# A cross-attention block on eight cores: separate instruction orders for VectorE and ScalarE, a seventh value buffer, casts of the feed-forward weights on ScalarE, and table loads set by hand

## The chip, the cores and the metric

The kernel runs on the 8 cores of one Trainium2 chip. Each core computes 256 of the 2048 output rows and talks to no other core. The time of a run is the device time of the slowest core in microseconds (us). A core has five engines with an instruction queue each: TensorE (PE in the rows; its weight loads are PEld), VectorE (DVE), ScalarE (ACT), GpSimd (POOL) and SyncE (SP), which here issues all DMAs. Engines wait for each other through semaphores alone, and each works through its own queue in order.

## The reference

```python
x = _attn(_ln(x, g1, b1), _ln(x, g1, b1), Wq1, Wk1, Wv1, Wo1, bo1) + x   # keys: the 2048 tokens
x = _attn(_ln(x, g2, b2), context, Wq2, Wk2, Wv2, Wo2, bo2) + x          # keys: 1601 context tokens
x = _geglu_ff(_ln(x, g3, b3), Wp, bp, Wf, bf) + x                        # a * gelu(gate), 256 -> 2*1024 -> 256
```

x is 2048x256, the context 1601x192, both attentions have 16 heads of 64, everything is float32. Layer norm, softmax and the exact gelu are the usual ones.

## The kernel before

Matrix products that need it are done in two parts: a value is cast to the matmul's format (`hi`), what the cast lost is subtracted (`lo`), and products of both are summed. So most operands pass through a cast and a subtraction.

The work is 16 units, 8 for each attention layer, a unit being a pair of heads. A unit goes over its keys in tiles of 128: 16 tiles in units 0 to 7 and 13 in units 8 to 15. For each tile TensorE makes `scores` (L660, L666), ScalarE takes the exponential into one of 4 buffers `probs` (L872), GpSimd adds it into `sums` (L633; of the last unit of a layer the last 3 tiles are left out), and TensorE multiplies with the values into `attn_out` (L680, the job "pv", which takes all tiles waiting). While unit u runs, the jobs that prepare unit u+1 are put between the tiles by the table `PLACES`, one string for each tile:

- q, k0 to k3: queries, and keys in four chunks (L758, L734). ScalarE casts the result (L914, L909), VectorE subtracts (L1064), SyncE copies the low half.
- m0 to m7: the largest score of each query. TensorE writes two products into `max_scores`, a ring of 3 banks (L697), VectorE reduces each (L1001). A chunk's two maxes need that chunk of keys whole. After m7 VectorE forms `query_max` (L1005), TensorE turns it ("row", L762), ScalarE negates it, and a DMA places it for the next unit's scores.
- v: two key tiles of a value quarter (two units' values; L747), which ScalarE copies to `v_sb` (L921). `v_sb` holds two quarters. wk and wv: the split of the next weights on VectorE (L986, L988). sum and y: the denominators and the output projection of the unit before (L776, L784), with a reciprocal and a product on VectorE (L1069, L1072).
- ff0 to ff11: cast and subtraction of the feed-forward weights, in pieces of 128x512, both on VectorE (L986, L988), all in unit 15; their load ("lff") is issued in unit 14.

Three stretches lie outside the units: the start (layer norm of all tokens, transposes "turn", `xn_hi` and `xn_lo`, the first keys, values and maxes), the change of layers before unit 8 (last sum and y, layer norm, value quarters 4 and 5, q and maxes of unit 8), and the end (sum, y, layer norm, the feed-forward layer). In these `schedule()` gives one list of jobs:

```python
steps = [Step([job]) for job in start]
...
jobs = [("sum", u - 1), *fill[:4], ("y", u - 1), ("stats", 1), ("std", 1), *fill[4:6],
        ("norm", 1), *fill[6:8], ("ln", 1), *fill[8:9], ("q", u), *fill[9:10]]
```

and every engine goes over the same list and does its own part of each job. In units the order is also the same for all engines.

## Time and profile before

| | us |
|---|---|
| median of 3 runs (584.8 to 588.21) | 585.22 |
| the profiled execution | 585.63 |
| its span, from first to last instruction, on the slowest core (core 1) | 583.5 |
| spans of the 8 cores | 579.6 to 583.5 |
| TensorE busy | 535.9 (92%) |
| VectorE busy | 383.6 (66%) |
| ScalarE busy | 294.2 (50%) |
| GpSimd busy | 291.0 (50%) |

The profiled execution took 2.1 us more than its span, and 0.4 us more than the median. The rows below are of that execution, on core 1. Times in rows are us from the span's start; "x4" is the number of instructions merged in one row; what stands in brackets is the idle time of the engine just before the row and what ended it. Start and end of a matmul are modelled, so a row of matmuls can hide a short wait in its own length.

### The profile page before, as it was taken

To read this page: it belongs to the slowest core of one execution; us is meant where nothing else is said; L and a number is where in the kernel's file an instruction comes from. 1 tells how busy PE (TensorE), PEld (TensorE's weight loads), DVE (VectorE), ACT (ScalarE), POOL (GpSimd) and SP (SyncE) were. 2 spreads that over 40 slices of the span, in tenths; PEclk is the share of its full clock that TensorE was granted. 3 is DMA by queue.
4 is the path that set the end of the run, shared out by engine and by line. 5 is a ranking of instruction groups with operands and counts; after the bars stand their busy time and mean duration, and the time that the engine had idled before them with its cause. 6 is when DMAs were issued, how large, how long until landed. Compare 5 with 4: busy or idle time off the path is not lost.

```text
span 583.5 us, 9636 instructions; the slowest of 8 cores (579.6 to 583.5 us)
## 1 busy us (share of the span) xinstructions
PE 535.9 (92%) x3550; PEld 424.8 (73%) x3550; DVE 383.6 (66%) x671; ACT 294.2 (50%) x558; POOL 291.0 (50%) x228
## 2 busy tenths in 40 slices
PE   0577999999999999999999989999999999997768
PEld 0457777787778778787776876778787888775467
DVE  4966463767656675765866358597666857589854
ACT  1523646456465554646463636646465555643331
POOL 5330346654746557374876005675655555676400
PEclk9879999999999999999999989999999999998959
DMA  7511310204021130302120103113021201170000
GB/s 207 157 36 37 90 39 18 74 10 110 2 61 39 41 79 3 85 15 73 46 53 16 34 12 75 38 47 88 17 70 30 69 24 44 38 245 11 1 0 19
DMA packets 21052, 31.40 MB, mean 54 GB/s; under 512 B 3085, under 2 KB 13454, under 8 KB 20750
## 3 DMA queue, kind: packets, MB, share of 16 engines
q1 hardware_dynamic: 21006, 30.79, 20.3%
q8 instruction: 29, 0.48, 0.3%
q14 instruction: 17, 0.14, 0.1%
HBM read 15.53 MB, written 0.26 MB: 27 GB/s over the span
## 4 chain that ended last, share of the span: by engine, by line
PE 84%; DVE 8%; ACT 3%; DMA 2%; issue 2%; SPq 0%; DVEq 0%; ACTq 0%
PE attn_out L680 17%; PE work L734 12%; PE work L747 11%; PE max_scores L697 11%; PE scores L660 10%; PE scores L666 9%; DMA v_sb<-x 2%; PE work L784 2%; PE scores L747 2%; PE max_scores L846 2%; PE work L758 2%; DVE k_both L1064 1%; ACT k_both L909 1%; PE work L776 1%; DVE xn_lo L988 1%
## 5 line engine op out<-in xcount | busy, mean ns | idle before, releaser
L633 POOL TENSOR_TENSOR sums<-sums,probs 128x512 f32<-128x512 f32 (+1 forms) x194 | 251.0, 1294 | 115.1 <-ACT probs L872 107.9
L872 ACT ACTIVATE probs<-scores 128x512 f32<-128x512 f32 (+1 forms) x232 | 136.2, 599 | 128.7 <-PE scores L666 109.7
L1001 DVE TENSOR_REDUCE part_max<-max_scores 128x1 f32<-128x512 f32 (+2 forms) x256 | 148.1, 628 | 42.0 <-PE max_scores L697 39.0
L660 PE MATMUL scores<-q_hi,k_both 128*128 128x256 f32 (+1 forms) x464 | 132.1, 308 | 0.4 <-ACT probs L872 0.4
L666 PE MATMUL scores<-q_lo,k_one 65*128 65x256 f32 (+1 forms) x464 | 121.3, 284 | 0.4 <-DMA q_lo<-max_rows 0.3
L680 PE MATMUL attn_out<-probs,v_sb 128*64 128x256 f32 (+1 forms) x928 | 121.0, 390 | 0.0
L1064 DVE TENSOR_TENSOR k_both<-work,k_both 64x512 fp32r<-64x512 f32 (+2 forms) x122 | 76.6, 628 | 63.4 <-ACT k_both L909 62.1
L660 PEld LDWEIGHTS scores<-q_hi,k_both 128*128 128x128 f32 (+1 forms) x464 | 87.7, 189 | 28.5 <-issue 19.2
L697 PE MATMUL max_scores<-k_both,q_hi 128*128 128x512 f32 (+2 forms) x256 | 81.5, 396 | 10.3 <-DVE k_both L1064 7.2
L666 PEld LDWEIGHTS scores<-q_lo,k_one 65*128 65x128 f32 (+1 forms) x464 | 88.0, 190 | 2.9 <-issue 0.5
L680 PEld LDWEIGHTS attn_out<-probs,v_sb 128*64 128x64 f32 (+1 forms) x928 | 59.6, 137 | 39.9 <-issue 11.7
L633 POOL TENSOR_TENSOR sums<-probs 128x512 f32<-128x512 f32 x16 | 20.8, 1302 | 122.3 <-ACT probs L872 119.0
L909 ACT CAST k_both<-work 64x512 fp32r<-64x512 f32 (+2 forms) x122 | 65.0, 533 | 31.5 <-PE work L734 29.6
L697 PEld LDWEIGHTS max_scores<-k_both,q_hi 128*128 128x128 f32 x256 | 41.4, 192 | 25.3 <-DVE part_max L1001 8.2
L921 ACT COPY v_sb<-work 128x512 f32<-128x512 f32 (+1 forms) x51 | 29.2, 575 | 42.9 <-PE work L747 42.8
L747 PE MATMUL work<-w_v_parts,xn_hi 128*128 128x256 f32 x232 | 41.7, 281 | 0.0
L734 PE MATMUL work<-xn_hi,w_k 128*128 128x512 f32 x116 | 37.4, 405 | 0.0
L747 PEld LDWEIGHTS work<-w_v_parts,xn_hi 128*128 128x128 f32 x232 | 34.5, 189 | 0.9
L1069 DVE RECIPROCAL sum_recip<-work 128x256 f32<-128x256 f32 x14 | 24.5, 1749 | 3.3 <-PE work L776 3.3
L1078 DVE TENSOR_TENSOR x_own<-x_own,work 128x512 f32<-128x512 f32 x14 | 9.6, 686 | 25.7 <-PE work L784 25.7
L1064 DVE TENSOR_TENSOR q_lo<-work,q_hi 64x256 fp32r<-64x256 f32 x30 | 12.6, 421 | 18.1 <-ACT q_hi L914 17.7
L734 PEld LDWEIGHTS work<-xn_hi,w_k 128*128 128x128 f32 x116 | 21.4, 189 | 4.3
(136 smaller groups left out, 660.8 us busy)
## 6 DMA issues: line engine op xcount, KB each, us to landing
k_one<-k_both SPq DMA_DIRECT2D x64, 128.0 KB, 2.3
k_one<-k_both SPq DMA_DIRECT2D x48, 100.0 KB, 2.2
w_qk<-wqk SPq DMA_DIRECT2D x16, 256.0 KB, 3.0
v_sb<-x SPq DMA_DIRECT2D x4, 512.0 KB, 9.7
w_v<-wv SPq DMA_DIRECT2D x8, 256.0 KB, 3.1
w_o<-wo SPq DMA_DIRECT2D x16, 128.0 KB, 2.1
v_sb<-wp SPq DMA_DIRECT2D x1, 2048.0 KB, 10.5
k_one<-k_both SPq DMA_DIRECT2D x16, 100.5 KB, 2.2
```

Source lines behind the costliest of these rows:

```text
L633: nc.gpsimd.tensor_tensor(acc, probs[0:rows, (g - 1) % RING, :] if t == 1 else acc, probs[0:rows, g % RING, :], ALU.add).then_inc(sums_add ...
L660: nc.tensor.matmul(dst, k_both[b][a][:, cut], q_hi[b][a][:, :], start=True, stop=False)
L666: last = nc.tensor.matmul(dst, k_one[b][a][:, cut], q_lo[b][:, a, :], start=False, stop=True)
L680: last = nc.tensor.matmul(out_bank[a * HALF:(a + 1) * HALF, 0:QUERIES], v_sb[0:m, Q % 2, t, col:col + HALF], probs[0:m, g % RING, a * QUER ...
L697: nc.tensor.matmul(max_banks[n % 3][:, 0:width], q_hi[T % 2][a][:, i * P:(i + 1) * P], k_both[T % 2][a][:, start:start + width], start=Tru ...
L734: last = nc.tensor.matmul(work[:, 0:width], w_k[0:rows, part, :], src[0:rows, start:start + width], start=(n == 0), stop=(n == len(terms) ...
L747: last = nc.tensor.matmul(work[0:m, (t % 2) * QUARTER:(t % 2 + 1) * QUARTER], src[0:rows, t * P:t * P + m], w_v_parts[Q % 2][0:rows, part, :],
L872: nc.scalar.activation(probs[0:m, g % RING, :], score_banks[g % 2][0:m, :], ACT.Exp, scale=SCALE).then_inc(probs_ready, 1)
L909: last = nc.scalar.copy(k_both[T % 2][a][rows, start:start + width], work[rows, 0:width])
L921: nc.scalar.copy(v_sb[0:m, Q % 2, 2 * n:2 * n + tiles, :], work[0:m, 0:tiles * QUARTER].rearrange("p (t n) -> p t n", n=QUARTER)).then_inc ...
L1001: nc.vector.tensor_reduce(part_max[:, a * Q_TILES + i, j:j + 1], max_banks[n % 3][:, 0:width], AX.X, ALU.max).then_inc(max_taken, 1)
L1064: last = nc.vector.tensor_tensor(lo, work_of(job)[rows, 0:width], hi.bitcast(FP32), ALU.subtract)
```

## The change

There are seven parts.

1. Between the units each engine may have an order of its own: `Step` gets `vector` and `scalar` beside `jobs`, and a table `BETWEEN` has, for the start, the change of layers and the end, one string each for TensorE (with GpSimd and SyncE), VectorE and ScalarE.
2. TensorE's own order there is another one too, and so are the places in most units.
3. `values` are spread otherwise. Quarter 6 goes to a new buffer `v_late`, which lies in the memory of `xn_lo`, dead after layer 0. So quarter 6 is begun at the change of layers (3 of its 7 jobs) and ends in units 8 and 9; quarter 7 lies in units 10 to 13. Before, quarter 6 lay in units 10 and 11 and quarter 7 in units 12 and 13. The number of value jobs is the same.
4. The feed-forward weights are loaded in unit 12 instead of 14, into the half of `v_sb` that quarter 5 leaves.
5. Their cast goes from VectorE to ScalarE (the subtraction stays on VectorE), and pieces 0 to 3 go from unit 15 to unit 14.
6. ScalarE runs a one-column activation ("table") at three places between units, so that the table of exp or gelu is loaded there: among the transposes of the start, after v.5.2 at the change of layers, and at the end before the square root.
7. In units 14 and 15 sum, y, the maxes and pv have other places, as in the other units.

```diff
-    def __init__(self, jobs, tile=None, copy_out=None):
+    def __init__(self, jobs, tile=None, copy_out=None, vector=None, scalar=None):
         self.jobs, self.tile, self.copy_out = jobs, tile, copy_out
+        self.vector = jobs if vector is None else vector
+        self.scalar = jobs if scalar is None else scalar
...
+BETWEEN = {
+    "start": (
...
+        "token_stats.0 token_stats.1 token_norm.0 token_stats.2 wv.0 token_norm.1 split.0.0 token_stats.3 "
...
+    "end": (
+        "sum y ln.2",
+        "sum y stats.2 norm.2 ln.2",
+        "table.2 std.2 ln.2",
+    ),
+}
...
+def stretch(name, u, copy_out=None):
+    jobs, vector, scalar = (between(words, u) for words in BETWEEN[name])
+    head = Step([], copy_out=copy_out, vector=vector, scalar=scalar)
+    return [head] + [Step([job], vector=(), scalar=()) for job in jobs]
...
+        token_memory = ExitStack()
+        xn_lo = sb("xn_lo", [P, DIM_TILES, TOKENS], FP32R, token_memory)
+        token_memory.close()
+        v_late = sb("v_late", [P, TOKEN_TILES, QUARTER])
...
+        def values_of(Q):
+            return v_late if Q == LATE else v_sb[:, Q % 2 if Q < LATE else 0, :, :]
...
-                        sp.wait_ge(values_used, FIRST_TILE[UNITS - 2])
+                        sp.wait_ge(values_used, FIRST_TILE[PAIRS + 2 * PER_QUARTER])
...
+                if kind == "table":
+                    nc.scalar.activation(preloaded[:, :], eps_col[:, :], (ACT.Exp, ACT.Exp, ACT.Gelu)[job[1]])
+                    return
...
+                if kind == "ff":
...
+                    raw, hi, _ = ff_piece(k)
+                    nc.scalar.copy(hi, raw).then_inc(ff_hi_ready, 1)
+                    return
...
-                    split(raw, hi, lo, ff_hi_ready, ff_weights_ready, k)
+                    raw, hi, lo = ff_piece(job[1])
+                    dve.wait_ge(ff_hi_ready, job[1] + 1)
+                    nc.vector.tensor_tensor(lo, raw, hi.bitcast(FP32), ALU.subtract).then_inc(ff_weights_ready, 1)
...
             for step in STEPS:
-                for job in step.jobs:
+                for job in step.vector:
                     job_part(job)
```

The order on VectorE in the start, before: from the statistics of token group 2 on (`v_sb` holds the tokens here; L977 normalises a group, L1094 casts it, L986 and L988 split the key weights).

```order
L967 BN_STATS stats<-v_sb 128x6 x4
L970 BN_AGGR moments<-stats 128x2 x4
L974 RECIPROCAL rstd<-std 128x4
L977 TENSOR_SCALAR v_sb<-v_sb,moments,rstd 128x256 x4
L1093 COPY xq_t<-probs 128x256
L1094 CAST xn_hi<-probs 128x512
L1093 COPY xq_t<-probs 128x256
L1094 CAST xn_hi<-probs 128x512
L986 CAST w_k<-w_qk 128x256
L988 TENSOR_TENSOR w_k<-w_qk,w_k 128x256
L967 BN_STATS stats<-v_sb 128x6 x4
L970 BN_AGGR moments<-stats 128x2 x4
```

The same place now:

```order
L1073 BN_STATS stats<-v_sb 128x6 x4
L1076 BN_AGGR moments<-stats 128x2 x4
L1092 CAST w_v_parts<-w_v 128x512
L1094 TENSOR_TENSOR w_v_parts<-w_v,w_v_parts 128x512
L1080 RECIPROCAL rstd<-std 128x4
L1083 TENSOR_SCALAR v_sb<-v_sb,moments,rstd 128x256 x4
L1187 COPY xq_t<-probs 128x256
L1188 CAST xn_hi<-probs 128x512
L1073 BN_STATS stats<-v_sb 128x6 x4
L1076 BN_AGGR moments<-stats 128x2 x4
L1187 COPY xq_t<-probs 128x256
L1188 CAST xn_hi<-probs 128x512
```

The split of the value weights (L1092, L1094 with `w_v_parts`), which stood ahead of the statistics of group 1, now stands ahead of the normalisation of group 1, and the statistics of group 3 have gone ahead of the second cast and the split of the key weights.

The order on TensorE in the start, before: from the first four max products on (L697), with key chunks (L734, six matmuls) and value jobs (L747, twelve).

```order
L697 MATMUL max_scores<-k_both,q_hi 128x512 x4
L734 MATMUL scores<-xn_hi,w_k 128x512 x2
L734 MATMUL scores<-xn_lo,w_k 128x512 x2
L734 MATMUL scores<-xn_hi,w_k 128x512 x2
L697 MATMUL max_scores<-k_both,q_hi 128x512 x2
L747 MATMUL scores<-w_v_parts,xn_hi 128x256 x2
L747 MATMUL scores<-w_v_parts,xn_lo 128x256 x2
L747 MATMUL scores<-w_v_parts,xn_hi 128x256 x4
L747 MATMUL scores<-w_v_parts,xn_lo 128x256 x2
L747 MATMUL scores<-w_v_parts,xn_hi 128x256 x2
L697 MATMUL max_scores<-k_both,q_hi 128x512 x2
L734 MATMUL work<-xn_hi,w_k 128x512 x2
```

The same place now:

```order
L781 MATMUL max_scores<-k_both,q_hi 128x512 x4
L818 MATMUL scores<-xn_hi,w_k 128x512 x2
L818 MATMUL scores<-xn_lo,w_k 128x512 x2
L818 MATMUL scores<-xn_hi,w_k 128x512 x2
L831 MATMUL scores<-w_v_parts,xn_hi 128x256 x2
L831 MATMUL scores<-w_v_parts,xn_lo 128x256 x2
L831 MATMUL scores<-w_v_parts,xn_hi 128x256 x4
L831 MATMUL scores<-w_v_parts,xn_lo 128x256 x2
L831 MATMUL scores<-w_v_parts,xn_hi 128x256 x2
L818 MATMUL work<-xn_hi,w_k 128x512 x2
L818 MATMUL work<-xn_lo,w_k 128x512 x2
L818 MATMUL work<-xn_hi,w_k 128x512 x2
```

Behind key chunk 1 there was nothing ahead of its first max products; now a value job and key chunk 2 stand there.

The order on VectorE from the maxes in unit 14 to the first feed-forward piece, before; three more pairs like the last one follow, then a reciprocal.

```order
L1001 TENSOR_REDUCE part_max<-max_scores 128x1 x12
L1005 TENSOR_REDUCE query_max<-part_max 128x4
L1069 RECIPROCAL sum_recip<-work 128x256
L1072 TENSOR_TENSOR o_norm<-o_raw,sum_recip 128x256
L1078 TENSOR_TENSOR x_own<-x_own,work 128x512
L986 CAST xn_hi<-v_sb 128x512
L988 TENSOR_TENSOR xn_lo<-v_sb,xn_hi 128x512
```

The same place now, up to the y of unit 14:

```order
L1107 TENSOR_REDUCE part_max<-max_scores 128x1 x8
L1131 TENSOR_TENSOR xn_lo<-v_sb,xn_hi 128x512
L1107 TENSOR_REDUCE part_max<-max_scores 128x1 x2
L1131 TENSOR_TENSOR xn_lo<-v_sb,xn_hi 128x512
L1107 TENSOR_REDUCE part_max<-max_scores 128x1 x2
L1131 TENSOR_TENSOR xn_lo<-v_sb,xn_hi 128x512
L1107 TENSOR_REDUCE part_max<-max_scores 128x1 x2
L1111 TENSOR_REDUCE query_max<-part_max 128x4
L1163 RECIPROCAL sum_recip<-work 128x256
L1166 TENSOR_TENSOR o_norm<-o_raw,sum_recip 128x256
L1131 TENSOR_TENSOR xn_lo<-v_sb,xn_hi 128x512
L1172 TENSOR_TENSOR x_own<-x_own,work 128x512
```

Four subtractions of feed-forward pieces (L1131) now stand between the maxes of unit 14 and behind its o_norm, and the casts are gone from VectorE.

## Rows read from the trace of the kernel before

**Rows 1.** The page's first lines: span; busy time, share and instructions of TensorE.
```profile
span 583.5 us, 9636 instructions; the slowest of 8 cores (579.6 to 583.5 us)
...
PE 535.9 (92%) x3550; PEld 424.8 (73%) x3550; DVE 383.6 (66%) x671; ACT 294.2 (50%) x558; POOL 291.0 (50%) x228
```

**Rows 2.** Windows (start:end, length, busy time by engine, granted TensorE clock, DMA).
```profile
30.45:60.75 30.30, 23.61 (x131) 20.20 (x132) 18.10 (x32) 8.20 (x15) 5.23 (x4) 0.89 0.15 33
...
231.84:265.71 33.87, 33.87 (x232) 26.80 (x230) 20.71 (x32) 18.27 (x35) 19.24 (x16) 1.00 0.19 44
...
317.88:347.33 29.45, 26.17 (x177) 22.50 (x174) 14.44 (x30) 11.80 (x23) 0.00 (x0) 0.96 0.07 23
...
501.48:525.35 23.87, 23.79 (x159) 17.90 (x158) 17.20 (x30) 13.70 (x28) 16.07 (x13) 1.00 0.58 173
525.35:546.90 21.55, 18.29 (x122) 12.89 (x122) 20.82 (x23) 7.83 (x15) 14.50 (x11) 0.92 0.02 7
546.90:561.28 14.38, 5.83 (x31) 3.48 (x27) 9.20 (x19) 4.66 (x8) 0.00 (x0) 0.71 0.00 1
```

**Rows 3.** TensorE's waits: who was waited for, us in total, times, longest.
```profile
PE max_scores L697 <- DVE k_both L1064: 7.2, 4, 2.7
```

**Rows 4.** Timeline of VectorE, the opening (start, us, what, idle before).
```profile
6.54 0.80 DVE L986 CAST w_v_parts<-w_v 128x512 fp32r<-128x512 f32 x1
7.37 0.69 DVE L988 TENSOR_TENSOR w_v_parts<-w_v,w_v_parts 128x512 fp32r<-128x512 f32 x1
...
19.02 1.38 DVE L988 TENSOR_TENSOR w_k<-w_qk,w_k 128x256 fp32r<-128x256 f32 x1
```

**Rows 5.** Timeline of TensorE, the opening.
```profile
37.48 1.18 PE L697 MATMUL max_scores<-k_both,q_hi 128*128 128x512 f32 x2 [2.69 <-DVE k_both L1064]
...
45.72 0.73 PE L697 MATMUL max_scores<-k_both,q_hi 128*128 128x512 f32 x2 [2.69 <-DVE k_both L1064]
...
52.43 0.73 PE L697 MATMUL max_scores<-k_both,q_hi 128*128 128x512 f32 x2 [1.26 <-DVE k_both L1064]
```

**Rows 6.** Timeline of ScalarE: first exp of each layer, and the end.
```profile
61.55 1.28 ACT L872 ACT_TABLE_LOAD   x1
62.85 0.60 ACT L872 ACTIVATE probs<-scores 128x512 f32<-128x512 f32 x1
...
347.96 1.28 ACT L872 ACT_TABLE_LOAD   x1
...
555.95 0.30 ACT L857 ACTIVATE std<-moments,eps_col 128x2 f32<-128x2 f32 x1 [7.15 <-DVE moments L970]
```

**Rows 7.** The chain that ended last: a value job of each layer.
```profile
46.45 1.44 PE work L747 x12
...
337.01 1.18 PE work L747 x10
```

**Rows 8.** Timeline of TensorE, between the layers and in unit 8.
```profile
344.21 0.27 PE L762 MATMUL scores<-ident,query_max 128*4 128x128 f32 x1 [1.30 <-DVE query_max L1005]
...
351.97 0.45 PE L734 MATMUL work<-ctx_hi,w_k 128*128 128x400 f32 x1 [1.36 <-DVE k_both L1064]
...
364.09 1.61 PE L697 MATMUL max_scores<-k_both,q_hi 128*128 128x402 f32 x4
```

**Rows 9.** Timeline of VectorE, units 14 and 15 and the end.
```profile
515.53 5.10 DVE L1001 TENSOR_REDUCE part_max<-max_scores 128x1 f32<-128x400 f32 x10 [0.36 <-PE max_scores L697]
...
527.34 0.69 DVE L988 TENSOR_TENSOR xn_lo<-v_sb,xn_hi 128x512 fp32r<-128x512 f32 x1
...
530.53 1.65 DVE L988 TENSOR_TENSOR xn_lo<-v_sb,xn_hi 128x512 fp32r<-128x512 f32 x1
...
550.08 1.75 DVE L1069 RECIPROCAL sum_recip<-scores 128x256 f32<-128x256 f32 x1
```

**Rows 10.** Timeline of TensorE, unit 15 and the last sum.
```profile
535.03 1.21 PE L784 MATMUL work<-w_o,o_norm 128*128 128x256 f32 x4 [2.08 <-issue]
...
548.21 0.60 PE L776 MATMUL scores<-sums,ones 128*64 128x256 f32 x4
```

More of the change, by code:

```diff
@@ L138 @@
         "ctx0",
[L139 to L140 removed]
+        "ctx1 pv",
+        "v3 y wo",
     )
@@ L298, in schedule @@
[L298 to L301 removed]
+            steps += stretch("change", u, u - 1)
         for t, jobs in enumerate(unit_jobs(u)):
             steps.append(Step(jobs, (u, t), u - 1 if t == 0 and u not in (0, PAIRS) else None))
[L304 removed]
@@ L305, in schedule @@
[L305 to L307 removed]
+    return steps + stretch("end", UNITS, UNITS - 1)
 WORK = ("turn", "ctx", "k", "q", "v", "row", "sum", "y", "ln")
```

286 lines of the change are left out of this document (153 added, 133 removed), and 26 rows, old and new, of tables (BETWEEN, VALUES).

## The prediction

> **What bounds the kernel now.** I read the page's busy times first. TensorE is busy for 535.9 of 583.5 us [rows 1], and no other engine for more than 384, so what can be won is the 47.6 us in which TensorE stands, and the time in which its clock is low. The windows then say where that is. In the middle of a layer there is nothing to win: unit 5 (231.84 to 265.71) is busy for 33.87 of 33.87 us at a granted clock of 1.00 [rows 2]. The losses lie in four stretches [rows 2]: the second half of the start (30.45 to 60.75: 6.7 us idle, clock 0.89), the change of layers (317.88 to 347.33: 3.3 us idle, clock 0.96), unit 15 (3.3 us idle, clock 0.92) and the chain behind the last sum (8.6 us idle of 14.38). What lies ahead of the first of them waits for the tokens, whose load and first normalisation stand as before. The waits and the timelines name what TensorE waits for in each stretch, and the orders of both kernels say whether that still stands in front of it. The sum is made against the profiled execution's 585.63 us (2.1 more than its span, 0.4 above the median).
>
> **The start.** The view of waits puts 7.2 us on max products that wait for VectorE's `k_both` [rows 3]. Three of these four waits, 2.69, 2.69 and 1.26 us, are the 6.6 us of the second half [rows 5]. The reader is to see that each has the same form: a key chunk is done, ScalarE casts it, VectorE subtracts, and TensorE, whose next order is that chunk's maxes, stands. In the new order a value job and a key chunk stand between key chunk 1 and its maxes, and three to four jobs behind the later ones. A value job of layer 0 is 12 matmuls and takes 1.44 us [rows 7]; a chunk is six matmuls of twice the width, so about as long. So 2.8 us or more stand against a wait of 2.69, and twice that where the clock is low. I take all three waits as gone: **-6.6**.
>
> The wait at 37.48 also comes ahead of a stretch at half clock: two max products there take 1.18 us, and two at 45.72 take 0.73 [rows 5]. The mean clock of 0.89 says that 22% of the 30.3 us, 6.7 us, ran at 1.2 GHz, which cost up to 3.3. With the wait gone the work from the first maxes on is unbroken, and the clock should rise some microseconds earlier: I take **-1.0**, bounds 0 and -2.
>
> Against this, three things. The split of the value weights (0.80 and 0.69 us [rows 4]) lay in a gap in which VectorE waits for tokens. Now it stands behind the statistics of group 2 and ahead of normalisation 1, so that everything behind is up to 1.5 us later. The split of the key weights stays slow where GpSimd works (its subtraction took 1.38 [rows 4]), and the table load (1.28 [rows 6]) now stands on ScalarE among the transposes, ahead of the last three, whose results are needed later. Followed through the orders, the first max products start some 0.9 us later: **+0.9**, bounds 0 and +1.9. Last, m6 and m7 now stand together ahead of the row, with one value job behind them, where VectorE needs four reductions (0.51 each for the narrower ones of layer 1 [rows 9]): **+0.5** for a wait there, bounds 0 and +1.3. And the first exp of layer 0 loses its table load of 1.28, of which 0.3 reaches TensorE as far as I can follow it: **-0.3**, bounds 0 and -0.7. Together **-6.5**, from -4.0 to -7.9.
>
> **The change of layers.** It holds 3.3 us of idle time [rows 2], 1.30 of it before the row [rows 8], and the clock of 0.96 means 2.4 us at half rate, a loss of 1.2. The opening of unit 8 adds 1.36 [rows 8]: the first exp of layer 1 stands behind a table load of 1.28 [rows 6], the cast of key chunk 0 behind that exp, and chunk 1 on TensorE behind that. In all 5.9 us. The three value jobs of quarter 6 that now lie here (3 x 1.18 [rows 7] = 3.5 us) cost nothing in the sum, since units 10 to 13 lose them; what they do is to fill. What stays: VectorE has 16 reductions of 0.51 [rows 9], the q subtraction and now also a weight split here, some 10 us behind the q cast, against some 9 to 10 of TensorE's work, and the first key chunk of unit 8 must still be cast and subtracted before its work buffer is free, which the value job now put there waits for. I leave 1.4 for these: **-4.5**, bounds -2.5 (the clock falls as before and the waits between maxes stay) and -5.9.
>
> **Units 8 to 13.** The value jobs are spread; TensorE's work is equal. Four max products of unit 8 fill 1.61 us [rows 8], nearer to the pace of VectorE's reductions (0.51 [rows 9]) than to TensorE's; I put the wait hidden there at 0.5 us, once in unit 8 and once in unit 9, and a value job among them covers part of it. Units 11 to 13 change little: **-0.5**, bounds -1.0 and +1.0. The load of the feed-forward weights moves two units ahead, past SyncE's copies of key chunk 3; in unit 14 it stood in the same place and TensorE waited for no DMA there [rows 2], so nothing.
>
> **Unit 14.** Here the change adds. Pieces 0 to 3 bring four casts to ScalarE (busy 13.70 of 23.87 us, so there is room) and four subtractions to VectorE (17.20 of 23.87 [rows 2]), and three of them stand between the maxes. A subtraction took 0.69 us with GpSimd at rest and 1.65 with GpSimd adding [rows 9]; GpSimd is busy for 16.07 of 23.87 us [rows 2]. Before, ten reductions in a row took 5.10 [rows 9], just what TensorE's work beside them takes. With 2.1 to 5.0 us more in that row, less what the ring of three banks and the spreading of m7 to the next tile take up, the row, the reciprocal behind it (1.75 [rows 9]) and y come late: **+2.3**, bounds +0.2 and +3.5. Queued behind the subtractions are the last maxes, for which TensorE waits.
>
> What the Trainium skill says in "SBUF — State Buffer", section "Who interferes with whom", speaks against this move: a VectorE instruction with two SBUF inputs and a GpSimd instruction that reads SBUF shut each other out, and the later one waits for the whole of the other. The rows agree that it is 0.96 us longer, not that it waits for a whole add. By that page four subtractions could wait out an add each, and the whole would come to 572.
>
> **Unit 15.** VectorE was busy for 20.82 of 21.55 us [rows 2]: twelve casts and subtractions, so that o_norm came late and y waited for 2.08 [rows 10], then ran at half clock. Idle are 3.3 us; the clock of 0.92 means 3.4 us at half rate, a loss of 1.7. With no casts and eight subtractions (8 x 1.65 = 13 at most) VectorE has room, y stands four tiles behind its sum, and both losses go. ScalarE now has a cast of about the length of an exp (0.60 [rows 6]) beside each of five exps in a row; I allow 0.4 for that: **-4.6**, bounds -3.0 and -5.0.
>
> **The end.** The last sum ends at 548.81 [rows 10] and its reciprocal starts at 550.08 [rows 9], since VectorE still has weight pieces. With the casts gone it should start at once: **-1.2**, bounds 0 and -1.3. The rest of the chain stands. The gelu table preloaded there gives nothing: the square root behind it needs another table, so it is loaded, replaced and loaded again where it was before. That adds one load and a one-column activation, 1.6 us, in a gap of 7.15 [rows 6]: 0.
>
> On such loads the Trainium skill, "ScalarE: Activation LUTs", section "What ACT_TABLE_LOAD costs", gives about 1.28 us and a drain of about 1.38 behind it. The trace agrees with the first only: the exp starts 0.02 us behind the load [rows 6]. With the drain the sum would be lower by some 2 us, since two loads leave the path, and the added one would still fit into its gap.
>
> **Sum.** -6.5 - 4.5 - 0.5 + 2.3 - 4.6 - 1.2 = -15.0, so 585.63 - 15.0 = **570.6 us**. All worst ends give -4.0 - 2.5 + 1.0 + 3.5 - 3.0 = -5.0, or 580.6; all best ends give -7.9 - 5.9 - 1.0 + 0.2 - 5.0 - 1.3 = -20.9, or 564.7.
>
> **The rivals.**
> - *VectorE stays the pace of the maxes.* In the start and the change the jobs put ahead of the maxes only move the wait to the next ones, since VectorE's 18.10 us in 30.3 [rows 2] must fit into fewer. Then these two terms fall to -4.0 and -2.5: 575. Against it: VectorE is 60% busy there, so its waits are latency, not load.
> - *The subtractions dam unit 14 and ScalarE paces unit 15.* +3.5 and -3.0: 573.4. For it: GpSimd adds for two thirds of unit 14, so most of the three subtractions meet an add. With the first rival 578.
> - *Slower than before.* The stall in unit 14 brings the clock down there, as the waits of unit 15 did, and the casts keep TensorE waiting often enough that it stays down through unit 15. Then the last 9 us of unit 14's work take 18, with the stall of 3.5, and unit 15, 16.5 us of work without its 5.0 of losses, takes 33 instead of 21.55: +24 in all. The other terms give -12.7, so the time is about 597. It decides where TensorE does more than 14 of those 25.5 us of work at half rate (14.2 + 3.5 - 5.0 = 12.7). Against it: behind the wait of 2.08 the clock came back within the unit, which had 0.92 on average [rows 2].
> - *The change doesn't do what it says* is true of the gelu table, at no cost; for the rest the built orders show it.
>
> **How the numbers follow.** The forecast and its neighbourhood (566 to 574) get 0.62, the first two rivals alone 0.22, both together or a part of the gain lost elsewhere 0.09, a gain larger than all my middle terms (below 566) 0.05, slower 0.02. One per cent (5.9 us), about what a measurement of this kernel can tell from no change, lies at 579.4. Faster by over 1%: 0.91; within 1%: 0.07; slower: 0.02. The range is 563 to 578: the lower end allows for waits that modelled matmul times hide, the upper one holds both rivals.
>
> **What would show it.** In the profile after: no wait of a max product for `k_both` over 1 us between 30 and 55 us, and the first scores at 54 to 56.5 instead of 60.75; a change of layers with three more value jobs that is about 1 us shorter; unit 14 longer than 23.87 us, with TensorE waiting for `part_max` or `query_max`, and `xn_lo` between the reductions; unit 15 at 16 to 18.5 us at a clock near 1.00; the last reciprocal right behind its sum; three table loads at the end with the second still waiting for `moments`. The prediction is wrong if the clock of the start stays low up to its end, if unit 14 grows by more than 3.5 us, or if exp, not VectorE, becomes what TensorE waits for in units 14 and 15.

## The result, and the profile after

The changed kernel takes 567.43 us in the median of 4 runs (567.17 to 568.16), the kernel before beside it 584.8 to 588.2; here and in the experiments, runs in which a part of the cores ran at a lower clock throughout are left out. The ratio is 0.9689 with a 95% interval of 0.9655 to 0.9723. Forecast were 570.6 us and 563 to 578. The profiled execution took 567.39 us, on core 4, against 585.63 before [rows 1].

The page after, its first lines (span; busy time, share and instructions of each engine):

```profile
span 565.1 us, 9649 instructions; the slowest of 8 cores (562.8 to 565.1 us)
...
PE 529.2 (94%) x3550; PEld 420.7 (74%) x3550; DVE 375.4 (66%) x659; ACT 301.3 (53%) x574; POOL 291.4 (52%) x228
```

TensorE stands for 35.9 us instead of 47.6, and is busy for 6.7 us less with the same 3550 matmuls, mostly since fewer of them ran at the low clock. These are the windows after that answer to [rows 2], in the same order of columns: the second half of the start, the change of layers, unit 14, unit 15, and from the last sum to the feed-forward layer.

```profile
30.57:52.01 21.44, 20.77 (x133) 17.92 (x133) 18.11 (x32) 9.67 (x17) 5.23 (x5) 1.00 0.23 53
...
309.75:338.89 29.14, 28.36 (x208) 25.02 (x205) 15.46 (x32) 14.28 (x28) 0.00 (x0) 1.00 0.13 33
...
489.30:513.71 24.41, 24.09 (x159) 18.08 (x158) 19.65 (x34) 15.49 (x32) 16.44 (x13) 1.00 0.17 40
513.71:530.75 17.04, 16.36 (x119) 11.39 (x119) 15.07 (x12) 11.68 (x22) 15.27 (x11) 1.00 0.03 9
530.75:541.75 11.00, 4.08 (x26) 2.41 (x23) 6.59 (x13) 4.55 (x8) 0.01 (x1) 0.80 0.00 1
```

The clock column is what to read first: in the start, the change and unit 15 it is 1.00 where it was 0.89, 0.96 and 0.92. The last pair of windows isn't the same stretch: the one before ends 1.60 us into the feed-forward layer, whose first matmul starts at 559.68 there, so 12.78 us stand against the 11.00. The length of each stage, from the starts of the first scores of the units on the two profiled cores, gives the balance; in some rows the spread over the eight cores stands beside it.

| stage | before | after | difference | forecast |
|---|---|---|---|---|
| first max products to first scores | 30.30 (27.9 to 32.1) | 21.44 (21.4 on all) | | |
| start and unit 0 | 93.91 | 84.66 | -9.25 | -6.5 |
| units 1 to 6 | 200.45 | 201.56 | +1.1 | 0 |
| unit 7, up to its sum | 23.52 | 23.53 | 0 | 0 |
| change of layers (28.3 to 29.5 before, 29.1 after) and units 8 to 13 | 29.45 + 154.15 | 29.14 + 150.41 | -4.05 | -5.0 |
| unit 14 | 23.87 | 24.41 | +0.5 | +2.3 |
| unit 15 | 21.55 (20.0 to 21.6) | 17.04 (17.0 to 17.1) | -4.5 | -4.6 |
| last sum to the last feed-forward matmul | 33.81 | 31.57 | -2.2 | -1.2 |
| sum | | | -18.4 | -15.0 |

TensorE in the opening, for [rows 5]: the max products of key chunks 1 and 2, and the last four.

```profile
36.41 0.73 PE L781 MATMUL max_scores<-k_both,q_hi 128*128 128x512 f32 x2
...
41.72 0.62 PE L781 MATMUL max_scores<-k_both,q_hi 128*128 128x512 f32 x2
...
45.51 1.82 PE L781 MATMUL max_scores<-k_both,q_hi 128*128 128x512 f32 x4
```

None stands for `k_both` any more. The last row holds a hidden wait: four products in 1.82 us, where pairs take 0.62 to 0.73. The change of layers has two rows of this kind:

```profile
330.64 2.46 PE L781 MATMUL max_scores<-k_both,q_hi 128*128 128x400 f32 x6
...
333.51 1.50 PE L781 MATMUL max_scores<-k_both,q_hi 128*128 128x402 f32 x4
```

These ten products take 3.64 us up to the jobs behind them, where a pair without a wait takes 0.36; an estimate from these numbers is some 1.8 us of hidden wait. VectorE, which reduces them, is busy for 5.53 of the 5.95 us from 327.56 to 333.51.

VectorE in unit 14 and at the last sum, for [rows 9]:

```profile
505.10 0.69 DVE L1131 TENSOR_TENSOR xn_lo<-v_sb,xn_hi 128x512 fp32r<-128x512 f32 x1
...
506.67 0.80 DVE L1131 TENSOR_TENSOR xn_lo<-v_sb,xn_hi 128x512 fp32r<-128x512 f32 x1
...
508.37 1.02 DVE L1131 TENSOR_TENSOR xn_lo<-v_sb,xn_hi 128x512 fp32r<-128x512 f32 x1
...
512.60 1.75 DVE L1131 TENSOR_TENSOR xn_lo<-v_sb,xn_hi 128x512 fp32r<-128x512 f32 x1
...
519.41 6.83 DVE L1131 TENSOR_TENSOR xn_lo<-v_sb,xn_hi 128x512 fp32r<-128x512 f32 x4
...
532.69 1.76 DVE L1163 RECIPROCAL sum_recip<-scores 128x256 f32<-128x256 f32 x1 [0.78 <-PE scores L860]
```

The first three stand among the maxes and take 2.51 us together, not three times 1.65; the fourth stands behind o_norm. In unit 15 they do take 1.71 each. What sets the length is the GpSimd add that runs when the subtraction begins:

```profile
505.39 1.54 POOL L717 TENSOR_TENSOR sums<-sums,probs 128x512 f32<-128x512 f32 x1 [0.64 <-ACT probs L956]
...
507.56 1.28 POOL L717 TENSOR_TENSOR sums<-sums,probs 128x512 f32<-128x512 f32 x1 [0.63 <-ACT probs L956]
...
512.28 1.53 POOL L717 TENSOR_TENSOR sums<-sums,probs 128x512 f32<-128x512 f32 x1 [0.40 <-ACT probs L956]
```

These adds end at 506.93, 508.84 and 513.81, and the second, third and fourth subtraction end some 0.55 us behind them, at 507.47, 509.39 and 514.35. The first began ahead of its add and took 0.69; that add took 1.54 instead of 1.28. So it is on all eight cores: of the 96 subtractions of these weights, the 80 that began within an add end 0.55 us behind that add, and the other 16 take 0.68 to 0.69.

The last reciprocal starts 0.05 us behind its sum (532.04 + 0.60), where it was 1.27.

ScalarE at the end, for [rows 6], and the one wait left in the opening of unit 8, for [rows 8]:

```profile
531.35 1.28 ACT L962 ACT_TABLE_LOAD   x1
...
532.85 1.28 ACT L941 ACT_TABLE_LOAD   x1
538.03 0.30 ACT L941 ACTIVATE std<-moments,eps_col 128x2 f32<-128x2 f32 x1 [3.90 <-DVE moments L1076]
...
542.58 1.28 ACT L1060 ACT_TABLE_LOAD   x1
```

```profile
342.72 0.39 PE L831 MATMUL work<-w_v_parts,ctx_hi 128*128 128x256 f32 x1 [0.92 <-DVE k_both L1158]
```

### The profile page after: what moved, and what is told of

Its sections match the earlier page's. It is cut to its first block, busy times and chain, and to the rows that moved or that the text cites. A ratio compares the mean times of both kernels' runs of the same rounds, so it can differ in the third digit from the quotient of the medians.

```text
span 565.1 us, 9649 instructions; the slowest of 8 cores (562.8 to 565.1 us)
## 1 busy us (share of the span) xinstructions
PE 529.2 (94%) x3550; PEld 420.7 (74%) x3550; DVE 375.4 (66%) x659; ACT 301.3 (53%) x574; POOL 291.4 (52%) x228
## 4 chain that ended last, share of the span: by engine, by line
PE 87%; DVE 7%; ACT 2%; DMA 2%; issue 1%; SPq 0%; DVEq 0%; ACTq 0%
PE attn_out L764 19%; PE work L818 12%; PE scores L744 11%; PE work L831 11%; PE max_scores L781 9%; PE scores L750 9%; DVE part_max L1107 3%; PE work L868 2%; PE work L842 2%; PE scores L831 2%; PE max_scores L930 2%; DMA v_sb<-x 2%; PE work L860 1%; PE scores L911 1%; DVE stats L1073 1%
## 5 line engine op out<-in xcount | busy, mean ns | idle before, releaser
L764 PE MATMUL attn_out<-probs,v_sb 128*64 128x256 f32 x824 | 106.5, 388 | 0.0
L1009 ACT CAST k_both<-work 64x512 fp32r<-64x512 f32 (+2 forms) x122 | 64.8, 531 | 31.2 <-PE work L818 29.6
L764 PEld LDWEIGHTS attn_out<-probs,v_sb 128*64 128x64 f32 x824 | 52.7, 136 | 33.9 <-issue 7.6
L1021 ACT COPY v_sb<-work 128x512 f32<-128x512 f32 (+1 forms) x44 | 25.4, 581 | 30.5 <-PE work L831 30.3
L831 PE MATMUL work<-w_v_parts,xn_lo 128*128 128x256 f32 x116 | 23.3, 282 | 0.0
```

Source lines behind the costliest of these rows:

```text
L764: last = nc.tensor.matmul(out_bank[a * HALF:(a + 1) * HALF, 0:QUERIES], values_of(Q)[0:m, t, col:col + HALF], probs[0:m, g % RING, a * QUE ...
L831: last = nc.tensor.matmul(work[0:m, (t % 2) * QUARTER:(t % 2 + 1) * QUARTER], src[0:rows, t * P:t * P + m], w_v_parts[Q % 2][0:rows, part, :],
L1009: last = nc.scalar.copy(k_both[T % 2][a][rows, start:start + width], work[rows, 0:width])
L1021: nc.scalar.copy(values_of(Q)[0:m, 2 * n:2 * n + tiles, :], work[0:m, 0:tiles * QUARTER].rearrange("p (t n) -> p t n", n=QUARTER)).then_in ...
```

## The experiments

Twelve runs, in three groups on one chip each (the first four of the table, the next four, the last four). All are made from the changed kernel; line numbers in their rows are those of their own files. In the last group the changed kernel ran once more: 567.71 us (567.52 to 568.19). The kernel before took 584.5 to 585.2 us beside each group (median), so times of different groups compare to some 0.6 us only.

| run | what differs from the changed kernel | us (lowest to highest) | ratio to before, 95% |
|---|---|---|---|
| start_old | the whole start as before | 578.03 (575.81 to 578.98) | 0.9875 (0.9846 to 0.9903) |
| waits_back | old order from key chunk 1 on | 577.03 (575.24 to 577.71) | 0.9857 (0.9829 to 0.9885) |
| opening_old | old order up to the first maxes | 567.83 (567.39 to 568.62) | 0.9707 (0.9691 to 0.9724) |
| wv_gap | value weights split in the gap | 566.86 (566.26 to 567.02) | 0.9687 (0.9672 to 0.9703) |
| no_preloads | no table loads set by hand | 570.21 (569.99 to 570.40) | 0.9757 (0.9743 to 0.9772) |
| change_old | old change of layers | 577.45 (576.65 to 577.89) | 0.9880 (0.9865 to 0.9894) |
| fill_back | quarter 6 out of the change | 572.51 (571.65 to 572.85) | 0.9799 (0.9782 to 0.9815) |
| pieces_15 | pieces 0 to 3 in unit 15 | 570.26 (569.98 to 570.93) | 0.9760 (0.9745 to 0.9774) |
| after_again | nothing | 567.71 (567.52 to 568.19) | 0.9708 (0.9693 to 0.9723) |
| improved | three places taken back | 565.95 (565.38 to 566.47) | 0.9676 (0.9661 to 0.9692) |
| casts_vector | casts on VectorE | 575.89 (575.39 to 577.81) | 0.9853 (0.9832 to 0.9874) |
| change_order | old order at the change alone | 571.50 (571.36 to 574.05) | 0.9786 (0.9758 to 0.9814) |

**The start: waits or clock?** The forecast put 6.6 us on three waits and 1.0 on the clock; the stage lost 8.9. Three runs take it apart.

```diff
# start_old: every engine has the one list of before; waits_back: the same from key chunk 1 on
-... split.3.0 k.1 v.0.0 k.2 m.2 v.0.1 m.3 v.0.2 k.3 m.4 v.0.3 split.3.1 m.5 v.0.4 m.6 m.7 ... v.0.5 row ...
+... split.3.0 split.3.1 k.1 m.2 v.0.0 m.3 k.2 m.4 v.0.1 m.5 k.3 v.0.2 m.6 v.0.3 m.7 v.0.4 v.0.5 row ...
# opening_old: the same up to there
-turn.0.0 turn.0.1 turn.1.0 load_wv.1 q split.0.0 split.0.1 turn.1.1 split.1.0 turn.2.0 k.0 ...
+load_wv.1 turn.0.0 turn.0.1 split.0.0 split.0.1 turn.1.0 turn.1.1 q split.1.0 split.1.1 ... k.0 ...
```

> The changed kernel with the start alone as before: one order for all three engines, the value weights split in the gap, no table load among the transposes. The forecast's own sum for the start and unit 0 was 6.5 us, so it expects 567.4 + 6.5 = 573.9. The two traces show 8.7 less up to the first scores and 0.5 less in unit 0, so if all of that belongs to this part the time is about 576.6. A rival says that part of the 9.3 is luck of the core that was profiled (the stretch from the first max products to the first scores takes 27.9 to 32.1 us on the eight cores before, 21.4 on each after): then 572 to 574.

> The changed kernel with its new opening, but from key chunk 1 on the old order, in which each chunk's max products follow right behind it. Theory of the forecast: three waits of 2.7, 2.7 and 1.3 us for the subtraction of a key chunk come back, 6.6 us, and the clock costs at most 1 more: 574 to 575, at a granted clock near 1.00 from 30 us on. Rival: the clock falls behind each of these waits, as it did in the kernel before (two max products in 1.18 us instead of 0.73), which costs up to 3.3 more: 576 to 577, with rows of 1.0 us and over for two max products behind the first wait.

> The changed kernel with the opening as before, up to the first max products, and the new order from key chunk 1 on. If the clock was won by the waits that are gone, the stretch from the first max products to the first scores stays near 21.4 us and the time at 567 to 568. If it was won in the opening (in the new one key chunk 0 already runs at the high clock, with 0.63 us for two matmuls; before, 1.05), then key chunk 1 and the first maxes run at half rate as before (3.6 us for what takes 1.9 and 2.2 instead of 1.4) and the time is 569.5 to 571.

The start is worth the whole difference between the traces: start_old's median is even above the 576.6 that the stages gave. It and waits_back lose 10.6 and 9.6 us, and opening_old 0.4, so nearly all of the gain lies behind key chunk 1. The two parts of it are seen best in start_old, on two cores in the same stretch, from the first max products to the first scores, here core 2 (first fence) and core 5 (second), with the clock in the third column from the right:

```profile
28.30:56.06 27.76, 20.65 (x132) 17.86 (x132) 18.11 (x32) 8.43 (x16) 5.22 (x4) 1.00 0.15 36
```

```profile
29.50:59.87 30.37, 23.58 (x132) 20.15 (x133) 18.11 (x32) 8.19 (x15) 5.22 (x4) 0.89 0.15 33
```

At a clock of 1.00 it takes 27.76 us, so the waits alone cost 27.76 - 21.44 = 6.3. The other core works the same list with the same waits and loses 2.6 more to the clock. The kernel's time is that of the slowest core, so one such core of the eight is enough. Where the clock goes is seen in waits_back, TensorE on its slowest core, core 3 (its first max products had run at the high clock):

```profile
36.98 0.73 PE L774 MATMUL max_scores<-k_both,q_hi 128*128 128x512 f32 x2 [2.69 <-DVE k_both L1151]
...
39.58 1.05 PE L774 MATMUL max_scores<-k_both,q_hi 128*128 128x512 f32 x2
...
45.22 1.22 PE L774 MATMUL max_scores<-k_both,q_hi 128*128 128x512 f32 x2 [2.69 <-DVE k_both L1151]
...
48.65 0.62 PE L774 MATMUL max_scores<-k_both,q_hi 128*128 128x512 f32 x2
```

and the same pairs on core 5 of that run:

```profile
34.86 0.73 PE L774 MATMUL max_scores<-k_both,q_hi 128*128 128x512 f32 x2 [2.69 <-DVE k_both L1151]
...
36.86 0.62 PE L774 MATMUL max_scores<-k_both,q_hi 128*128 128x512 f32 x2
```

The waits are equal to a hundredth, 2.69 us. Behind the first of them the clock falls on core 3 (a pair without a wait in 1.05 us) and stays on core 5 (0.62). So a wait of that length may or may not take the clock with it, and the forecast's bound of 2.0 for it was too low: on core 3 the stretch took 30.55 us, on core 5 27.59, 2.96 apart.

The kernel before had two low stretches on its profiled core, and only one of them stands behind a wait for `k_both`. The first of these waits lasts from 34.79 to 37.48 there [rows 5]:

```profile
30.45:34.79 4.34, 4.29 (x10) 2.61 (x10) 3.80 (x8) 0.44 (x1) 3.39 (x3) 0.61 0.18 42
...
37.48:41.00 3.52, 3.52 (x14) 3.33 (x15) 1.29 (x2) 0.00 (x0) 0.00 (x0) 0.52 0.23 53
```

So about half of the loss of the clock there came ahead of these waits, out of the old opening. opening_old still has it on its slowest core, core 1: 22.65 us from the first max products to the first scores at a granted clock of 0.92, where the changed kernel's profiled execution has 21.4 at 1.00 on all eight. The half behind the waits went with them; the other went with the new opening, as far as opening_old shows it.

**The split in the gap.**

```diff
-"token_stats.0 token_stats.1 token_norm.0 token_stats.2 wv.0 token_norm.1 split.0.0 ...
+"token_stats.0 wv.0 token_stats.1 token_norm.0 token_stats.2 token_norm.1 split.0.0 ...
```

> The changed kernel with the split of the first value weights back in the gap in which VectorE waits for tokens. The forecast put 0.9 us on its new place (up to 1.9), so 566.5. Rival, from the traces: the first max products start 19.3 us behind the statistics of token group 1 on seven cores after, 18.9 to 20.6 before, so the new place costs nothing and the time stays at 567.4.

The first max products now start 18.2 us behind the statistics of group 1 on six cores (18.2 to 18.3), where it was 19.3 on most, and the time falls by 0.6 to 0.9 (read across groups; the run improved below bears it out beside the changed kernel). So the new place does cost about what the forecast said, 1.1 us in the traces. The rest of the new opening wins it back, which the forecast had not counted: with the old opening and the split in the gap (opening_old) the distance is 18.8 to 19.4 us. That the profiled cores before and after start their maxes at the same time (30.45 and 30.57 us) hides this: the statistics of group 1 waited for their tokens until 9.87 us on the one and 11.27 on the other. The rival falls.

**The preloads.**

```diff
-"... k.0 turn.2.0 table.0 turn.2.1 ...   ... v.5.2 table.1 v.5.3 ...   "table.2 std.2 ln.2"
+"... k.0 turn.2.0 turn.2.1 ...           ... v.5.2 v.5.3 ...           "std.2 ln.2"
```

> The changed kernel without its three one-column activations, so that ScalarE loads its tables where the first exp and the first gelu need them. The forecast gave the one in the start 0.3 us (0 to 0.7), the one at the change of layers 1.36 (the wait in the opening of unit 8) and the one at the end nothing: 567.4 + 1.7 = 569.1, with unit 0 at 33.0 to 33.2 us instead of 32.65, a wait of about 2.2 us instead of 0.92 in the opening of unit 8, and an end of the same length. Rival: both loads had cover and only the orders won there; then 567.4. Second rival: the table loaded at the end costs something after all, so that without it the end is shorter: 0 to 1.5 us less there.

Unit 0 is 33.2 us instead of 32.7 on all cores: 0.5 for the first load. Unit 8 takes 25.7 instead of 24.7 on six cores, 27.2 on two. TensorE in its opening, core 0 and then core 7 (the slowest), first the wait:

```profile
342.25 0.39 PE L831 MATMUL work<-w_v_parts,ctx_hi 128*128 128x256 f32 x1 [1.90 <-DVE k_both L1158]
```

```profile
344.09 0.39 PE L831 MATMUL work<-w_v_parts,ctx_hi 128*128 128x256 f32 x1 [1.90 <-DVE k_both L1158]
...
345.41 0.61 PE L818 MATMUL work<-ctx_hi,w_k 128*128 128x400 f32 x1
```

Both wait for 1.90 us instead of 0.92. On core 7 the clock then falls (0.61 for a matmul that takes 0.38 to 0.45 otherwise), which costs another 1.5. The load at the end costs nothing and gives nothing: from the last sum to the feed-forward layer it is 11.0 to 11.8 us without it and 11.0 to 12.0 with it. So it is about as forecast for each of the three (0.5, 1.0 and 0 us, where 0.3, 1.36 and 0 were), but with the clock on top of the second: 0.5 + 2.5 us on the slowest core, and 2.8 measured.

**The change of layers: order or fill?**

```diff
# change_old and change_order: the list of before on all engines, v.6.0 to v.6.2 behind it
-sum v.4.0 v.4.1 v.4.2 y ... q v.5.2 m.0 v.5.3 m.1 v.5.4 m.2 v.5.5 m.3 m.4 m.5 v.5.6 m.6 m.7 v.6.0 row v.6.1 v.6.2
+sum v.4.0 v.4.1 v.4.2 v.4.3 y ... q v.5.2 m.0 m.1 m.2 v.5.3 m.3 m.4 m.5 v.5.4 m.6 m.7 row v.5.5 v.5.6 v.6.0 v.6.1 v.6.2
# VectorE: change_old "... norm.1 wv.6 q m.0 ...", change_order "... m.6 m.7 wv.6"; table.1 is out in change_old alone
# fill_back: the new order, v.6.0 to v.6.2 in units 8 and 9
-    8: ((6, 3), (6, 4)),
+    8: ((6, 0), (6, 1), (6, 2), (6, 3)),
```

> The changed kernel with the change of layers in the order of before, one for all engines and without the table load, and the three jobs of quarter 6 behind it, ahead of unit 8 (their weights are split ahead of q, where VectorE waits). If the order and the preload are what wins here, the waits of before come back: 3.3 us of idle time, 1.2 of the clock and 1.36 in the opening of unit 8, less 1.7 that still stands there now: 571.5 to 572. Rival: the three value jobs, which fill the time behind the row, are what wins, and the order gives only the preload's part: 568.5 to 569.

> The changed kernel without the three jobs of quarter 6 at the change of layers; they lie in units 8 and 9, so that TensorE's work is the same. If the fill is what hides the wait for the row and for the copy of it, the row waits again some 1.3 us for the last reductions, the first scores of unit 8 wait for the copy of the row with nothing between (some 1.5 to 2 us), and the clock falls as it did before: 570 to 571.5. Rival: the new order alone keeps TensorE busy, and the three jobs are neutral wherever they stand: 567.4 to 568.

> The kernel with the old order at the change of layers once more, without the wait of 4.3 us for the load of the next value weights that its first form had by its own doing: their split now stands behind the last maxes, and the table load is where the changed kernel has it. So the order alone differs. If it is worth what the forecast put on it: the waits among the maxes and for the row are back (some 2.5 us), with the clock at half rate behind the row (1 to 1.5 us): 570.5 to 571.5. Rival: the three value jobs behind the row cover all of it: 567.4 to 568.5.

change_old says nothing about the question: put ahead of q, the weight split waits 7.26 us for its load, and with it TensorE for 4.3 us, at half clock behind. That was its own doing. change_order has this mended: the change takes 31.8 to 31.9 us on the three cores whose clock stays at 1.00, so the waits alone cost 2.7, and 32.8 to 33.4 on the five whose clock falls, instead of 29.1. Core 6, the slowest: the row behind the last maxes, and the window from there to unit 8.

```profile
335.55 0.27 PE L844 MATMUL scores<-ident,query_max 128*4 128x128 f32 x1 [1.30 <-DVE query_max L1109]
```

```profile
330.00:342.59 12.59, 10.61 (x64) 9.42 (x64) 5.95 (x13) 3.13 (x7) 0.00 (x0) 0.86 0.08 22
```

The wait of 1.30 is that of [rows 8] and is back with the clock's fall behind it, though five value jobs stand behind the row: jobs behind a wait don't cover it. fill_back, TensorE on core 3, the slowest: the row again, and the first scores that need its copy.

```profile
334.82 0.27 PE L846 MATMUL work<-ident,query_max 128*4 128x128 f32 x1 [1.30 <-DVE query_max L1111]
...
337.24 0.55 PE L750 MATMUL scores<-q_lo,k_one 65*128 65x256 f32 x1 [1.57 <-DMA q_lo<-max_rows]
```

In change_order, with jobs behind the row, no score waits for the copy. So v.6.0 ahead of the row covers the last reductions, and v.6.1 and v.6.2 behind it cover the copy. Both are needed: without the order the time is 3.8 us longer than after_again, without the fill some 5 (on another chip). These prices aren't to be added to no_preloads' 2.8: over before, the change and units 8 to 13 gained 4.05 in all. On the slowest core each of the three runs loses the clock besides, as the kernel before did there on four of its eight cores (28.3 us on the other four).

**Units 14 and 15: the caster or the places?**

```diff
# pieces_15: unit 14 without ff0 to ff3, unit 15:
-        "",
-        "",
+        "ff0 ff1",
+        "ff2 ff3",
# casts_vector: nothing for ff on ScalarE; on VectorE
-                    dve.wait_ge(ff_hi_ready, job[1] + 1)
-                    nc.vector.tensor_tensor(lo, raw, hi.bitcast(FP32), ALU.subtract).then_inc(ff_weights_ready, 1)
+                    split(raw, hi, lo, ff_hi_ready, ff_weights_ready, k)
```

> The changed kernel with feed-forward pieces 0 to 3 at the start of unit 15 instead of in unit 14; ScalarE still casts. The forecast put 2.3 us (0.2 to 3.5) on them in unit 14; the trace shows it only 0.5 longer than before, at 24.41 us. So unit 14 should come back to 23.9. What the move bought is theory: VectorE's subtractions beside GpSimd's adds take 1.7 us each, so four more of them make VectorE busy for 20 to 22 us in a unit of 17; the last ones end 3 to 5 us behind the last sum, and the reciprocal waits for them: 570 to 572. Rival: the early pieces go where GpSimd is at rest (0.7 us each), all twelve still end in time, and the time is 567 or less.

> The changed kernel with the casts of the feed-forward weights on VectorE again, each ahead of its subtraction, at the new places. If the caster is what won unit 15: VectorE takes 0.42 us more for each cast in unit 14 (24.4 becomes 25 to 26) and 0.4 to 1.5 more for each of eight in unit 15, where it is busy for 15.1 of 17.0 us: 18 to 27 us of work, so unit 15 ends with pieces still open, y waits for o_norm, the clock falls, and the reciprocal behind the last sum is late: 572 to 576. Rival: the new places alone (four pieces in unit 14, y four tiles behind its sum) made the room, and the casts fit: 567.4 to 569.

pieces_15 meets the time but not the reason. Unit 14 gets 0.4 us back (24.0). Unit 15 takes 18.8 us on four cores and 20.0 to 20.1 on four, but not because of late subtractions: they end 1.8 us before the last sum does, and the reciprocal waits 1.82 us for TensorE. It is ScalarE that is late, with two casts ahead of an exp each time (first fence, core 7), and TensorE waits for its `probs` (second fence: a wait, twenty products with the values in 4.07 us instead of 2.38, and the unit's window with the clock):

```profile
514.49 1.13 ACT L983 CAST xn_hi<-v_sb 128x512 fp32r<-128x512 f32 x2
...
515.78 0.61 ACT L956 ACTIVATE probs<-scores 128x512 f32<-128x512 f32 x1
```

```profile
517.97 0.39 PE L744 MATMUL scores<-q_hi,k_both 128*128 128x256 f32 x1 [0.78 <-ACT probs L956]
...
519.65 4.07 PE L764 MATMUL attn_out<-probs,v_sb 128*64 128x256 f32 x20
...
513.14:533.22 20.08, 18.40 (x118) 12.26 (x118) 18.24 (x16) 13.47 (x26) 14.29 (x10) 0.92 0.03 7
```

casts_vector, core 0 (the slowest): VectorE among the maxes of unit 14 and at the last sum, then TensorE at the same places.

```profile
506.33 0.43 DVE L1079 CAST xn_hi<-v_sb 128x512 fp32r<-128x512 f32 x1
506.79 1.66 DVE L1081 TENSOR_TENSOR xn_lo<-v_sb,xn_hi 128x512 fp32r<-128x512 f32 x1
...
509.34 1.02 DVE L1079 CAST xn_hi<-v_sb 128x512 fp32r<-128x512 f32 x1
...
542.09 1.75 DVE L1156 RECIPROCAL sum_recip<-scores 128x256 f32<-128x256 f32 x1
```

```profile
508.99 0.45 PE L781 MATMUL max_scores<-k_both,q_hi 128*128 128x402 f32 x1 [0.79 <-DVE part_max L1094]
...
511.63 0.70 PE L781 MATMUL max_scores<-k_both,q_hi 128*128 128x402 f32 x1 [1.51 <-DVE part_max L1094]
...
544.55 2.04 PE L868 MATMUL scores<-w_o,o_norm 128*128 128x256 f32 x4 [6.00 <-DVE o_norm L1159]
```

Here unit 14 is dammed: 28.0 us on the one core whose clock stays at 1.00 and 28.4 to 29.6 on the others, with waits of 0.79 and 1.51 for `part_max` and the clock down behind them. From the last sum to the feed-forward layer it takes 15.4 us instead of 11.0 to 12.0, since the reciprocal waits for pieces until 542.09. But unit 15 itself takes 16.6 us, less than with ScalarE's casts. So the theory is wrong on unit 15: the four pieces less and y's place win it, whoever casts (no run takes these two apart), and what VectorE doesn't get done is paid behind the last sum. What the caster wins is unit 14 and the end. The rival, that the places alone made room for all of it, falls too.

**Three places taken back.** The split in the gap, no table at the end, and units 1 to 6 as before:

```diff
 for _u in (1, 2, 3, 4, 5, 6,):
...
-        "m1 k3 v0",
+        "m1 k3 v0 qk",
         "m2",
-        "pv",
-        "m3",
-        "qk m4",
-        "pv",
-        "m5 v1 m6",
+        "pv m3 pv",
+        "",
+        "m4",
+        "pv m5",
+        "v1 m6",
...
-        "table.2 std.2 ln.2",
+        "std.2 ln.2",
```

> The changed kernel once more, unchanged, beside the kernels of this group, so that differences of 1 to 3 us are read on one chip: 567.4, as before (566.9 to 568.2).

> The changed kernel with three places taken back: the split of the first value weights in the gap on VectorE (stage lengths showed 1.1 us less on most cores), the places of units 1 to 6 as before (28.65 to 34.68 us each instead of 28.90 to 34.88: 1.1 us in six units), and no table load at the end (the end was 0.24 us shorter without it). If the stages add up: 567.4 - 1.1 - 1.1 - 0.2 = 565.0. Rival: the old places of units 1 to 6 were fast only with the old start and the old unit 7 around them, and the slowest core hides the rest: 566.5 to 567.4.

improved is 1.8 us faster than the changed kernel beside it, and no run of the one reaches the other (565.38 to 566.47, and 567.52 to 568.19). Units 1 to 6 take 200.5 us together again, and the first max products stand 18.2 to 18.6 us behind the statistics on six cores. Where the changed kernel loses in these units its own trace shows, here in unit 2: the first scores behind products with the values, and the next ones of the same tile.

```profile
123.46 0.39 PE L744 MATMUL scores<-q_hi,k_both 128*128 128x256 f32 x1
...
123.80 0.28 PE L744 MATMUL scores<-q_hi,k_both 128*128 128x256 f32 x1
```

The first takes some 0.1 us more, and the changed places have five such spots in each of these units, where before and improved have two (units 1 to 4) or three (5 and 6). Max products behind the values cost about as much more, and of these the changed kernel has fewer; net 0.1 to 0.2 us a unit are left. Unit 6 has besides a wait of 0.31 for `part_max`, where it was 0.11.

Of the 2.4 us expected 0.2, the table at the end, was a misreading: that difference was one of the clock, as the end varies with it. y behind the last sum, on core 6 of this run and on core 4 of the changed kernel:

```profile
532.80 2.05 PE L861 MATMUL scores<-w_o,o_norm 128*128 128x256 f32 x4 [2.52 <-DVE o_norm L1159]
```

```profile
535.16 1.10 PE L868 MATMUL scores<-w_o,o_norm 128*128 128x256 f32 x4 [2.52 <-DVE o_norm L1166]
```

## Why the prediction was right, and where not

The time lies in the range, 3.1 us below the value; it fell by 18.4 us in the profiled spans instead of 15.0. The waits named were there and went. But several sizes missed, and that the sum comes out near is partly luck: too much was taken for unit 14, too little for the start and the end, and units 1 to 6 had no term. The sizes:

- **The start, -6.5, measured -9.3.** The term that was mis-sized is the clock: "I take -1.0, bounds 0 and -2". The three waits were sized well: 6.6 less 0.5 for the last maxes forecast, 6.3 shown at a clock of 1.00 (start_old, core 2). The clock gave 2.5 on the profiled core (30.30 against that 27.76), most of the "up to 3.3" that the paragraph itself had worked out from the granted clock of 0.89. I had argued that it would come back some microseconds earlier; in truth it hardly falls any more (21.4 us on each of 8 cores; 21.7 at 0.98 on two cores of after_again), and on the profiled core about half of the loss had come ahead of these waits, out of the opening. The lateness (+0.9) is shown by wv_gap, but is won back elsewhere in the opening; the table was 0.5 instead of 0.3. The bounds "from -4.0 to -7.9" aren't those of the terms either, which add up to -3.4 and -9.3. The first scores came at 52.0 us, ahead of the 54 to 56.5 forecast.
- **The change of layers and units 8 to 13, -5.0 together, measured -4.05.** The waits and the clock of the change itself went nearly as said: 29.14 us with three more jobs of 1.18, so 3.85 less, of which the profiled core's clock is 1.2. The change was to be about 1 us shorter and is 0.3 shorter. In the opening of unit 8 two thirds of the wait stay: the value job put there waits 0.92 us for the key chunk's bank, as the paragraph feared. With what else stands or is hidden in the change, more is left than the 1.4 allowed. The term of units 8 to 13, -0.5, has the wrong sign: without that opening they are 0.2 us longer. Units 8 and 9 gained the 0.5, but units 11 to 13 are each 0.2 to 0.3 us longer, net of the jobs moved; why, no run shows.
- **Units 1 to 6, 0, measured +1.1.** The prediction has no term for them, though part 2 of the change rewrites their places. improved shows that the places do it, and the rows above where.
- **Unit 14, +2.3, measured +0.5.** The step that missed is the price of the subtractions, three times some 1.65. Three of them took 0.69 to 1.02 us, and TensorE waited 0.20 for `part_max`. 1.65 is the price early in an add; these three began ahead of an add or 0.26 and 0.47 us before the end of one, and the prediction had not followed where the adds stand. The mechanism, a dam of the maxes, is real: with 2 us more on VectorE (casts_vector) it costs 3.5 us, and up to 5.1 with the clock. The second rival and that of a slower kernel had this mechanism. The result of 572, from "SBUF — State Buffer", section "Who interferes with whom", of the Trainium skill, didn't come. The rule that it was drawn from is borne out, the later one waiting until the other is done: in the 80 cases above the end lies 0.55 us behind the add's. What failed is to take a whole add for each: the extra over the 0.69 was 0, 0.1, 0.3 and 1.1 us. That the rows speak against such a wait was a misreading: the subtraction of 1.65 at 530.53 [rows 9] also ends 0.55 us behind an add, which ran from 530.13 to 531.63.
- **Unit 15, -4.6, measured -4.5.** Right in size; of its reasons the places are shown, the caster is not what wins it (casts_vector). ScalarE's casts cost more than the 0.4 allowed: TensorE stands for 0.7 us there, all of it for `probs`, which was named as a sign of a wrong prediction. In pieces_15, with two casts in a row, it loses 1.8 to 3 us.
- **The end, -1.2, measured -2.2.** The reciprocal is 1.24 us earlier on the profiled core (1.94 instead of 3.18 us behind the start of the sum). The other 1.0 is the clock in y (1.10 us instead of 1.64) and in the feed-forward layer, which varies between cores and runs. That the gelu table gives nothing is shown. The drain behind a table load, for which the Trainium skill ("ScalarE: Activation LUTs", section "What ACT_TABLE_LOAD costs") would have given 2 us more, isn't seen: without the preload the exp of unit 8 started 0.02 us behind its load as before.

The first rival, that VectorE stays the pace of the maxes in the start and the change, is seen in part: the last four max products of the start, 1.82 us with a hidden wait of some 0.5, and the two rows of the change with some 1.8.

## What to carry to other kernels

A wait of TensorE is priced at its length plus what the clock loses behind it, and where one core pays for the clock in a stretch and another doesn't, the slowest decides: take the loss whole when all that made it goes, instead of a share of it, and look whether the low stretch stands behind the wait or ahead of it. A VectorE instruction beside GpSimd's adds is priced by where in an add it begins, not by a mean. Work placed between a product and the one that needs its cast or reduction covers a wait only if it stands ahead of it; each of the two waits of a row needs its own. Compare each stage on all cores: where they agree to 0.05 us a difference of 0.2 is real, and where they don't, the clock is at work.

## What the runs showed of the hardware that was not expected

- Equal waits of 2.69 us at the same place of the same program were followed by a fall of the granted clock on one core and not on another (waits_back, cores 3 and 5); waits of 1.90 us likewise (no_preloads, cores 7 and 0).
- A VectorE subtraction of two SBUF operands that begins while a GpSimd add runs ends 0.55 us behind that add (80 of 80 in the changed kernel), so it took 0.80 and 1.02 us late in an add and 1.7 early in one (unit 15: four in 6.83); else it took 0.68 to 0.69.
- From the first scores of unit 0 to the last sum the stage lengths of the eight cores agree within some 0.05 us (unit 15 after: 17.0 to 17.1), but for unit 12 (25.41 to 25.67), so nearly all of the spread of the spans (562.8 to 565.1 us) comes from the opening's loads and the end's clock.
